# Down weights of the routed product read in place by TensorE, and the work around the seam dealt out anew

### What is the reference?

```python
x = x + _L0_xattn_ref(_layernorm(x), ctx_1024, W, b)       # first attention
# _L0_ffn_ref on the normalised rows:
logits = x @ gate_w
score = jax.nn.sigmoid(jnp.max(logits, axis=-1, keepdims=True))
top_id = jnp.argmax(logits, axis=-1)
xs = x * score
act = jax.nn.silu(xs @ rt_gate[e]) * (xs @ rt_up[e])       # e = top_id of the row
routed = act @ rt_down[e]
shared = _swiglu(x, sh_gate, sh_up, sh_down)
x = x + shared + routed
# then a second attention and a product with eight trees of depth 7
```

### What was edited?

`wd_now` goes: TensorE reads the experts of a unit itself and takes the down weights directly from `WD`. `WQT` gets a buffer of its own, as `WA` loses its tail. At the seam the first unit's gate and up weights are copied together, the second half's counts are made between two shared down products and read directly from PSUM, its `a_pack` runs in unit 5, and ScalarE scores it before it evacuates the first turned tiles. GpSimd scales two groups ahead of the second half's scatter calls instead of one. In the first stage, slots, Sigmoid and first scaling of the first half come one body later than its counts, and the scatter calls are dealt out in other portions (3, 7, 7, 6, 6, 3 for 6, 6, 6, 6, 6, 2).

```diff
-        WA = sb("WA", [P, C_RANK + P])
+        WA = sb("WA", [P, C_RANK])
-        WQT = WA[:, C_RANK:C_RANK + P]
+        WQT = sb("WQT", [P, P])
...
-        wd_now = [[WA[:, C_IN:C_IN + FC * P], WA[:, C_IN + FC * P:C_IN + 2 * FC * P]], [LG[:, :], cut.take("wd_now", FC * P)]]
...
-        ROUTES = {..., HG + 3: "count", NG + 1: "pack", NG + 2: "all"}
+        ROUTES = {..., HG + 3: "count", HG + 4: "slots", NG + 1: "pack", NG + 2: "all"}
-        CALLS = [0, 6, 12, 18, 24, 30, 32]
-        SCALED_IN = {HG + 4: (1, 2), HG + 5: (3,), HG + 6: (4, 5), HG + 7: (6,), HG + 8: (7,)}
+        CALLS = [(0, 0, 3), (3, 7, 10), (10, 14, 17), (17, 20, 23), (23, 26, 29), (29, 32, 32)]
+        SCALED_IN = {HG + 4: (1,), HG + 5: (2, 3), HG + 6: (4,), HG + 7: (5, 6), HG + 8: (7,)}
... GpSimd
-                if h and t % G == 2 and k + 1 < end:
-                    scale(k + 1)
+                if h and t % G == 2 and k + 2 < end:
+                    scale(k + 2)
...
-                if route == "count":
+                if route == "slots":
                     pool.wait_ge(scored, 1)
                     scale(0)
+                    pool.wait_ge(zeroed, 16 * 4)
+                    pool.wait_ge(placed, 1)
+                for t in range(calls[1], calls[2]):
+                    scatter(t, 0, HG)
...
             scale(HG)
+            scale(HG + 1)
... ScalarE
+                    if route == "slots":
                         score(0)
...
                 if route == "all":
+                    score(1)
                     r_evac_x(0, 0)
-                    score(1)
... TensorE
-                if m is not None:
+                if route == "all":
+                    s_down(2, 1)
+                    a_count(1)
+                    s_down(3, 1).then_inc(s_y_ps, 1)
+                    pe.wait_ge(a_k1, NG)
+                    r_turn(0, 0)
+                elif m is not None:
                     s_down(2).then_inc(s_y_ps, 1)
                 if route == "all":
-                    pe.wait_ge(a_k1, NG)
-                    r_turn(0, 0)
-                    a_count(1)
                     pe.wait_ge(w_exp, 48)
                     pe.wait_ge(routed, 1)
+                    first_experts.extend(experts_of(pe, 0))
...
                         i = pe.matmul(tile(bank(6), 2 * v + t), tile(ract[v], FC * t + c),
-                                      tile(wd_now[v][t], c), start=(c == 0), stop=(c == FC - 1))
+                                      cols(WD, experts[2 * v + t] * (FC * P) + c * P, P), start=(c == 0), stop=(c == FC - 1))
...
                 q = 2 * r
+                if not end:
+                    coming = experts_of(pe, r + 1)
                 if not first(r):
-                    r_down(r - 1, 1)
+                    r_down(r - 1, 1, was)
...
+                if r == HR - 1:
+                    pe.wait_ge(routed, 2)
... VectorE
                 if route == "all":
                     take_logits(m, 5)
                     a_choose(3)
-                    r_weights(0, 1, experts_of(dve, 0))
+                    dve.wait_ge(w_exp, 48)
+                    dve.wait_ge(routed, 1)
+                    now = experts_of(dve, 0)
+                    r_weights(0, 0, now)
+                    r_weights(0, 1, now)
...
-                if route == "all":
-                    a_counts()
...
+                if route == "slots":
+                    a_slots(0)
...
                     a_pack(0)
-                    dve.wait_ge(w_exp, 48)
-                    dve.wait_ge(routed, 1)
-                    r_weights(0, 0, experts_of(dve, 0))
...
-                if route == "count":
-                    a_slots(0)
... a_first_slots(1)
-                step(dve.tensor_tensor_scan(up, keeps[h], counts[:, 0:n * E], 0.0, ALU.mult, ALU.add))
+                    step(dve.tensor_tensor_scan(up, keeps[h], COUNTS_IN[1][1], 0.0, ALU.mult, ALU.add))
... r_mul
-                for t in range(n):
-                    dve.tensor_copy(wd_now[v][t], cols(WD, experts[2 * v + t] * (FC * P), FC * P))
...
             a_first_slots(1)
-            now = experts_of(dve, 0)
-            coming = r_first(0, now)
+            coming = r_first(0)
             a_slots(1)
-            r_second(0, now, coming)
-            now = coming
-            a_pack(1)
-            dve.wait_ge(routed, 2)
+            r_second(0, coming)
             for r in range(1, NR - 1):
+                if r == HR // 2:
+                    a_pack(1)
+                    dve.wait_ge(routed, 2)
```

More of the change, by code:

```diff
@@ L146, in program @@
         WORK = TREE_W + EXPERT_W
-        ARENA = WORK + 10984
+        ARENA = WORK + 10728
         arena_base = -(-nc.sbuf_base // 32) * 32
@@ L346, in program @@
         DVE_TREE = 1
-        ROUTES = {HG - 1: "choose0", HG: "choose0", HG + 2: "choose1", HG + 3: "count", NG + 1: "pack", NG + 2: "all"}
+        ROUTES = {HG - 1: "choose0", HG: "choose0", HG + 2: "choose1", HG + 3: "count", HG + 4: "slots",
+                  NG + 1: "pack", NG + 2: "all"}
         SCATTER_FROM = HG + 4
-        CALLS = [0, 6, 12, 18, 24, 30, 32]
-        SCALED_IN = {HG + 4: (1, 2), HG + 5: (3,), HG + 6: (4, 5), HG + 7: (6,), HG + 8: (7,)}
+        CALLS = [(0, 0, 3), (3, 7, 10), (10, 14, 17), (17, 20, 23), (23, 26, 29), (29, 32, 32)]
+        SCALED_IN = {HG + 4: (1,), HG + 5: (2, 3), HG + 6: (4,), HG + 7: (5, 6), HG + 8: (7,)}
         def phase_a(body):
@@ L360, in phase_a @@
                 body(stage(f), stage(f - 1), stage(f - 2), stage(f - 3), f % 2,
-                     range(CALLS[k], CALLS[k + 1]) if 0 <= k < len(CALLS) - 1 else (), ROUTES.get(f),
+                     CALLS[k] if 0 <= k < len(CALLS) else (0, 0, 0), ROUTES.get(f),
                      SCALED_IN.get(f, ()))
@@ L400, in program @@
                   (by_tile(SD[:, :]), sh_down.rearrange("(c i) h -> i c h", c=FC)), (GATE[:, :], gate),
-                  (WA[:, C_IN:C_RANK], const[:, C_IN:C_RANK]), (c_rout[:, :], const[:, C_RANK:C_END]), (b_in_c[:, :], b_in)]
+                  (WA[:, C_IN:], const[:, C_IN:C_RANK]), (c_rout[:, :], const[:, C_RANK:C_END]), (b_in_c[:, :], b_in)]
         @block.sync
@@ L571, in scatter, with a_body @@
                                         tile(rows_of(k), t % G), None).then_inc(scattered[v], 16)
-            def a_body(f, g, l, m, u, calls=(), route=None, rows=()):
+            def a_body(f, g, l, m, u, calls=(0, 0, 0), route=None, rows=()):
                 if f is not None:
                     rstd(0, f, a_mv1, a_ve1, a_rs1)
[L576 to L580, removed]
+                for t in range(calls[0], calls[1]):
                     scatter(t, 0, HG)
@@ L588, in a_body @@
                     rstd(1, g, a_mv2, a_ve2, a_rs2)
-                for t in calls[half:]:
-                    scatter(t, 0, HG)
-                if route == "count":
+                if route == "slots":
                     pool.wait_ge(scored, 1)
                     scale(0)
+                    pool.wait_ge(zeroed, 16 * 4)
+                    pool.wait_ge(placed, 1)
+                for t in range(calls[1], calls[2]):
+                    scatter(t, 0, HG)
             phase_a(a_body)
@@ L662, in scale @@
                 v = k % XB
+                act.wait_ge(scored, 1)
                 act.wait_ge(k_in[v], 16 * (k // XB + 1))
@@ L858, in r_gate_up, with s_down @@
                 i.then_inc(r_gu_ps, 1)
-            def s_down(start):
-                for j in (start, start + 1):
+            def s_down(start, n=2):
+                for j in range(start, start + n):
                     for c in range(FC):
@@ L876, in a_count @@
                 pe.matmul(COUNTS_IN[h][0], before[:, :], some, start=True, stop=True)
-                pe.matmul(COUNTS_IN[h][1], all_ones[:, :], some, start=True, stop=True).then_inc(r_cnt, 1)
+                if h:
+                    pe.matmul(et(COUNTS_IN[h][1]), all_ones[:, :], some.rearrange("p (t e) -> p e t", e=E),
+                              start=True, stop=True).then_inc(r_cnt, 1)
+                else:
+                    pe.matmul(COUNTS_IN[h][1], all_ones[:, :], some, start=True, stop=True).then_inc(r_cnt, 1)
             def merge_weights():
@@ L995, in a_body @@
                     pe.matmul(bank(2), GATE_hl, xn2T_l, start=False, stop=True).then_inc(a_g_ps, 1)
+            first_experts = []
             phase_a(a_body)
@@ L1034, in _, with r_down @@
             pe.wait_ge(a_rows, 16 * NG)
-            def r_down(r, v):
+            def r_down(r, v, experts):
                 pe.wait_ge(r_act, 2 * r + v + 1)
@@ L1041, in r_down, with r_body @@
                         i = pe.matmul(tile(bank(6), 2 * v + t), tile(ract[v], FC * t + c),
-                                      tile(wd_now[v][t], c), start=(c == 0), stop=(c == FC - 1))
+                                      cols(WD, experts[2 * v + t] * (FC * P) + c * P, P), start=(c == 0), stop=(c == FC - 1))
                 i.then_inc(r_y_ps, 1)
-            def r_body(r, u, end=False):
```

(66 more changed lines are left out.)

### What did one profiled run look like?

How to read it: one execution, slowest core, us unless ns; L and a number is a source line. 1 busy time by engine, 2 the same in 40 slices (tenths; PEclk the granted TensorE clock), 3 DMA queues, 4 the chain that set the end, 5 groups by cost and what they waited for, 6 DMA issues and landing times.

```text
span 830.8 us, 14920 instructions
## 1 busy us (share of the span) xinstructions
PE 783.3 (94%) x4464; PEld 631.7 (76%) x4464; DVE 669.4 (81%) x1810; ACT 549.1 (66%) x975; POOL 261.2 (31%) x301
## 2 busy tenths in 40 slices
PE   5899997897789899899999999999999999999997
PEld 4788776776789899877777777777777777777775
DVE  5888889886775688778888898888888888888774
ACT  3577667695323335377777678777777867877765
POOL 2332322666278254121331232132133123211000
PEclk9999999999899999999999999999999999999999
DMA  6346784552534343100000000000000000000000
GB/s 172 87 119 192 201 241 135 171 167 75 155 100 123 108 111 96 44 22 4 26 26 0 25 25 19 6 26 25 0 25 25 0 25 25 19 7 13 13 1 26
DMA packets 91176, 55.80 MB, mean 67 GB/s; under 512 B 13439, under 2 KB 87799, under 8 KB 90999
## 3 DMA queue, kind: packets, MB, share of 16 engines
q1 hardware_dynamic: 75440, 41.29, 17.5%
q0 software_dynamic: 4096, 8.40, 3.5%
q10 hardware_dynamic: 11591, 5.50, 2.4%
HBM read 32.23 MB, written 22.94 MB: 66 GB/s over the span
## 4 chain that ended last, share of the span: by engine, by line
PE 74%; DVE 11%; ACT 7%; issue 4%; another core or an unknown queue 2%; DVEq 0%; DMA 0%; POOL 0%; ACTq 0%; SPq 0%
PE PS L1088 7%; PE PS L841 7%; PE PS L1110 7%; PE PS L1090 7%; PE PS L1089 7%; PE PS L1112 6%; PE PS L1111 6%; PE PS L856 6%; PE PS L1097 3%; PE PS L1099 3%; PE PS L1041 3%; PE PS L864 2%; DVE xn L1169 2%; PE PS L1024 2%
## 5 line engine op out<-in xcount | busy, mean ns | idle before, releaser
L798 ACT ACTIVATE sil<-PS,b_in_c 128x512 f32<-128x512 f32 x256 | 162.2, 685 | 91.9 <-PE PS L1097 87.0
L1562 DVE TENSOR_TENSOR sil_l<-sil,sil_h 128x512 fp32r<-128x512 f32 x256 | 164.8, 685 | 48.6 <-ACT sil_h L806 48.6
L543 POOL TENSOR_TENSOR ve<-mv,eps 128x4 f32<-128x4 f32 x64 | 19.2, 299 | 444.1 <-DVE mv L1163 443.0
L806 ACT ACTIVATE sil_h<-sil 128x512 fp32r<-128x512 f32 x224 | 128.9, 631 | 0.0
L1110 PE MATMUL PS<-sil_h,wout_l 128*128 128x512 f32 x256 | 118.8, 464 | 1.7 <-DVE sil_l L1562 1.6
L1088 PE MATMUL PS<-x4T_h,win_l 128*128 128x512 f32 x256 | 102.5, 400 | 0.9 <-ACT sil L798 0.4
L1112 PE MATMUL PS<-sil_h,wout_h 128*128 128x512 f32 x256 | 100.7, 393 | 0.0
L1111 PE MATMUL PS<-sil_l,wout_h 128*128 128x512 f32 x256 | 100.2, 391 | 0.0
L1090 PE MATMUL PS<-x4T_h,win_h 128*128 128x512 f32 x256 | 99.9, 390 | 0.0
L1089 PE MATMUL PS<-x4T_l,win_h 128*128 128x512 f32 x256 | 99.8, 390 | 0.0
L1546 DVE TENSOR_SCALAR dec<-PS,b_in_c 128x512 bf16<-128x512 f32 x128 | 95.4, 745 | 3.9 <-PE PS L1090 2.1
(11 more groups left out here) (178 smaller groups left out, 1594.7 us busy)
## 6 DMA issues: line engine op xcount, KB each, us to landing
x_sorted<-zeros SPq DMA_DIRECT2D x4, 1280.0 KB, 6.8
xs_in<-x_sorted SPq DMA_DIRECT2D x20, 256.0 KB
y_sorted<-yo ACTq DMA_DIRECT2D x18, 256.0 KB
X<-in_x SPq DMA_DIRECT2D x16, 256.0 KB
rows<-xn SPq DMA_DIRECT2D x16, 256.0 KB
out<-res SPq DMA_DIRECT2D x16, 256.0 KB
ctxT<-in_ctx_t SPq DMA_DIRECT2D x16, 240.0 KB
ctx_rows<-in_ctx_kv SPq DMA_DIRECT2D x16, 240.0 KB
```

Of the source, the lines that this page charges most:

```text
L798: act.activation(tile(sil[p % 2], c, W), bank(2 * (p % 2) + c), ACT.Silu, bias=b_in_c[:, 2 * p + c:2 * p + c + 1]).then_inc(t_silu, 1)
L806: act.activation(tile(sil_h[p % 2], c, W), tile(sil[p % 2], c, W), ACT.Copy).then_inc(t_hi, 1)
L1562: dve.tensor_tensor(tile(sil_l[p % 2], c, W), tile(sil[p % 2], c, W), tile(sil_h[p % 2], c, W).bitcast(F32), ALU.subtract).then_inc(t_lo, 1)
```

### What were the times without the change?

| what | value |
|---|---|
| median of 3 runs | 827.63 us |
| the profiled execution's own time | 832.66 us |
| its span | 830.8 us |
| PE busy | 783.3 us, 94% of the span |
| VectorE (DVE) busy | 669.4 us, 81% |
| ScalarE (ACT) busy | 549.1 us, 66% |
| GpSimd (POOL) busy | 261.2 us, 31% |

### What did the forecast say?

TensorE was taken to bound the kernel in the routed product, waiting for VectorE at the seam. Gains of 6, 0.5 and 0.5 us, 7 less 2.5 given back or added as cost, made about 4.5 us: 823 us, range 817 to 832.

### Faster or slower?

New time over old: 0.9982, so close to no change.

The changed kernel takes 826.39 us (825.33 to 827.18, median of 20 runs) beside 827.85 us before (826.82 to 829.07, 20 runs): a ratio of 0.9982, 95% interval 0.9976 to 0.9989, about 1.5 us. The forecast was 823 us, so the time fell inside the range of 817 to 832 us, but only a third of the expected gain is there.

A forecast was written before the change was run, and what follows sets the result against it.

The forecast's parts named there:

- the 7 us of gain that I had added up: Whole kernel: 6 us at the seam, 0.5 from counts out of PSUM and earlier, 0.5 at the stage's end.
- VectorE's waits at the seam go, 6 us of start and clock: Seam, second and third units' products: waits for VectorE's `ract` shrink, 4.4 us of start and 1.6 us of clock.
- the 1.2 us that I took for an earlier product of unit 0's hidden layer: Seam, VectorE: `ract` of unit 0 was expected about 1.2 us earlier, part of the 4.4 us of start.
- 1 to 2 us are given back at unit 10, as the scatters move by 2.5 us: Load of the second half's first tiles: it waits for the last scatter, which moves only some 2.5 us; 1 to 2 lost.
- the 6 to 8 that I had set against it: Second half's first tiles: TensorE was expected there 6 to 8 us earlier, the scatters only some 2.5 us.
- The profile that I counted from: Unit 10 before the change: last scatter issued at 276.67 us, load at 279.17, turn at 284.85.
- The earlier count brings 0.5 us: Second half's counts: taking them straight out of PSUM and counting earlier give about 0.5 us together.
- The first stage is even: First stage: its changes were taken to bring neither gain nor loss.
- The pack in unit 5 and TensorE's reads of the experts may cost 1 us; at worst a read is exposed in every unit, 15 us: Routed units: cost of 1 us; at worst 0.8 us reads exposed in 19 units, about 837 us; slower overall 0.22.
- The end of the stage brings 0.5 us: End of the stage: shorter copies there bring another 0.5 us.

### Why was the prediction wrong?

The main cause: unit 10, the first of the second half of rows, can't be loaded before the last of 32 scatter calls on GpSimd, and those start only when the second half's slots (the places of its rows in the sorted list) are known. The change sped up the nine units before it by about 4 us but the slots came no earlier (225.40 us, against 225.22 us in a like execution before), and the last call after them started only 1.15 us earlier (272.28 against 273.43 us). TensorE's wait in front of unit 10 grew from 2.06 to 4.78 us. With half of these calls left out of both kernels the change was worth 6.7 us (826.00 and 819.26 us), close to the 7 us of gain that I had added up, though its terms came out otherwise; with all of them it is worth 1.5.

Step by step:

- *VectorE's waits at the seam go, 6 us of start and clock.* Right for the third unit, wrong for the second. With the pack (VectorE's list of the experts of each unit) moved away, the third unit's first products started 3.0 us earlier (230.13 for 233.10 us) and took 1.95 us for 3.39, so the clock's share came too. But the 1.2 us that I took for an earlier product of unit 0's hidden layer didn't: it starts at 222.80 us for 222.60. The wait of 2.0 us behind it is gone only because TensorE itself came later. It now waited 2.27 us for the choice of experts ahead of the counting products, and then the sixteen products of unit 0 took 3.75 us where they had taken 2.02. All in all unit 3 starts 4.4 us earlier, not 6.
- *1 to 2 us are given back at unit 10, as the scatters move by 2.5 us.* This step failed, and it is the one that made the miss: by the runs with half of the calls left out, 6.7 less 1.5, some 5.2 us were given back. TensorE came to unit 10 4.1 us earlier, not the 6 to 8 that I had set against it. In the traces 2.7 us of the lead went into the longer wait (4.78 us for 2.06), and the scatters moved by 1.15 us, about one scaling of rows (1.05 us) taken out of the chain. I had let the slots follow the shorter work of VectorE, where they hung on the first unit's products on TensorE, which came late and at half clock: from the turn of the last logits to the slots it took 14.88 us before and after. With the counts put back behind the down products, those ran in 2.02 us, the slots came at 224.38 us, 13.44 us behind that turn, unit 10 was 1.1 us earlier, and the kernel took 0.9969 of before (0.9960 to 0.9979) instead of 0.9982 (0.9976 to 0.9989).
- *The profile that I counted from.* It showed the tiles of unit 10 waiting for TensorE, but that execution had taken 832.66 us for a median of 827.85; its units 3 to 9 took 1.8 us longer, and a 2.12 us wait for the preceding unit's output to leave PSUM stood just ahead. In an execution of 828.15 us TensorE waited 2.06 us for the tiles. So there was no slack at unit 10 to spend.
- *The earlier count brings 0.5 us.* It cost instead: the turn of unit 0's tiles into columns was 0.7 us late, unit 1's 2.7 us. GpSimd's scalings, now sooner, also fell on VectorE's choice of experts, where two operations took 1.17 and 0.69 us for 0.29 each.
- *The first stage is even.* As forecast, no difference was found: with the old dealing of slots, Sigmoid, scaling and scatter calls put back, the kernel took 827.27 us, a ratio of 0.9989 (0.9978 to 0.9999) beside 0.9982 (0.9976 to 0.9989). A lead of 2.5 us in its 12th body was gone at the last.
- *The pack in unit 5 and TensorE's reads of the experts may cost 1 us; at worst a read is exposed in every unit, 15 us.* They cost nearly nothing. From turn to turn the units take 5.80 us before and after (231.92 to 237.72 us, 236.33 to 242.13 us), and the pack made one of them 6.14 us.
- *The end of the stage brings 0.5 us.* It brings 1.1: from unit 11 to the trees it takes 62.6 us for 63.7, in every trace of the changed kernel and its variants against every trace of the kernel before and its own. This gain lies behind unit 10, so it stays, and it may be most of the 1.5 us.

What the experiments leave open: GpSimd's scaling two groups ahead, alone in the kernel before, brought about 1.0 us (0.9988, 0.9978 to 0.9998), which fits the chain but is hardly clear of no gain at all. How much of the lead belongs to the down weights read in place and how much to the moved pack wasn't tried; the rows show it all between the turns of units 2 and 3 (5.80 us for 11.04), where the pack and the read behind it had held VectorE for 4.1 us and a pair of down weight copies for 0.5. Of the 5.2 us given back by the runs, the traces of the two whole kernels show 2.4 by unit 11 (4.1 us of lead at unit 9, 1.7 at unit 11); the rest isn't located.

On the clock: in the changed kernel the granted clock was 0.93 from 262 to 285 us, and behind the wait of 4.78 us in front of unit 10 eight down products took 1.91 us where they take 1.06, the step from the 2.4 GHz level to 1.2. With half of the calls left out the wait was gone and the clock 1.00, and units 9 to 11 took 10.7 us for 17.0, which saves 1.5 us more than the waited time itself. The change didn't bring this loss: in the kernel before, behind the 2.06 us wait, eight gate and up products took 1.92 us for 1.06, and units 10 to 11 took 6.59 us, where both kernels take 4.90 without the wait. It varies: in three executions, of the changed kernel and two variants, that waited 4.78, 4.81 and 4.63 us, units 10 to 11 took 6.28, 7.82 and 7.07 us. The changed kernel's profile has the shortest of these, so it shows less given back than its usual execution may. The Trainium skill, TensorE: Matmul & The Clock Gate, Part 1, has the half rate as the state of an idle engine; the trace agrees, with half clock behind the wait of 4.78 us. A wait of 2.27 us had it behind it too, where one of 2.01 us in the kernel before was followed by sixteen products in 2.02 us, at full clock.

### What carries over to other kernels?

A lead is worth only as far as the next point where the engine needs something from another chain; before counting it, find that point and ask what its chain starts from. Here a stage of twenty units had such a point in the middle, the load of unit 10. TensorE already waited 2.06 us there, so 4.1 us won ahead of it mostly made the wait longer, and 1.1 us won behind it stayed. By this account what shortens the chain that the load hangs on should be worth its length until the wait is gone; the two runs that bear on it (GpSimd's earlier scaling alone in the kernel before, about 1.0 us; the counts put back in the changed one, about 1.1 us) fit that but are hardly clear of the noise. A profile whose own time lies above the median can hide the wait that matters: compare its time with the median first, and where they differ take slack from it with care.

### What did the runs show of the hardware?

VectorE operations that ran beside a multiplication on GpSimd took several times as long: `lead * rank` 1.17 us for 0.29, the test for the best expert 0.69 for 0.29, a subtraction of eight numbers 0.95 for 0.17, while a reduction between them kept its 0.29 us. The Trainium skill, GPSIMD Engine Reference, 1. Specifications, says that the two engines share interfaces to SBUF and contend where a VectorE instruction has two SBUF inputs or uses a two-port mode. These rows agree: the slowed ones named so far have two inputs, and the reduction has one. Operations with one input were slowed as well beside such a multiplication: one on 40 elements took 1.52 us for 0.18 in the kernel before, and a pair of weight copies 1.69 us for 0.76 in the changed one. No run here shows whether they used such a mode.

Products whose weights lie at an address known only at run time, with a read of the experts once a unit, cost TensorE nothing that shows: a unit took 5.80 us from turn to turn with them and without.
